# Edge passes of a graph-attention kernel: logit finishing on GpSimd, one scan of double length, all gathered rows added on VectorE

## The diff under test

GpSimd finishes a batch's logits, in its own program between the gathers. The factor 1 - SLOPE on the relu part is put into att beforehand, once per layer. The own-row maximum and the tile maximum of each super are held side by side, so that one scan over eight columns gives both the maximum with the own rows and the running maximum; the scan over four columns and the steps around it fall away. VectorE adds the gathered rows of all eight tiles of a batch, TensorE of none. TensorE's transposition of the logits is placed one super later.

```
-ADDS = NT + TILES * 3 // 4
+ADDS = COLS
...
+        peaks, held = RW[:, 3622:3623 + 2 * NSUP], RW[:, 3799:3799 + 2 * NSUP]
+        pairs = lambda r: r.rearrange("p (s t) -> p s t", t=2)
+        peak, hold = pairs(peaks[:, 1:1 + 2 * NSUP]), pairs(held)
...
             def gathers(k, table):
+
+                def finished_logits(i, b):
+
+                    at = span(i, 2 * SLOTS, UN * b, UN)
+                    pool.wait_ge(s_st, lin(i, 2 * SLOTS, COLS * k + NT + UN * (b + 1)))
+                    pool.sem_inc(s_pass, 1)
...
+                        r = Rt[:, span(i, 2 * SLOTS, UN * b + lo, hi - lo)]
+                        F.step(pool.tensor_tensor(r, r, al, ALU.add))
+                    settled()
+                    F.step(pool.tensor_tensor(Rt[:, at], Rt[:, at], Eat[:, at], ALU.add))
+                    settled()
+                    F.step(pool.tensor_copy(lp[:, 0:GT], Rt[:, at]))
+                    settled()
+                    F.step(pool.tensor_tensor(lrest, Rt[:, at], lp[:, 0:GT], ALU.subtract))
+                    settled()
+                    F.step(pool.tensor_copy(lp[:, GT:2 * GT], lrest))
+                    settled()
+                    pool.tensor_tensor(lp[:, 2 * GT:3 * GT], lrest, lp[:, GT:2 * GT], ALU.subtract).then_inc(s_lp, 1)
...
                         pool.sem_inc(s_pass, 1)
+                        if c % BAT == BAT - 1 and c > BAT:
+                            finished_logits(i, b - 1)
...
                 supers(None, TAIL, NSUP - TAIL)
+                finished_logits(None, BATCHES - 1)
...
                         if t >= 3:
-                            if t % 4 == 2:
-                                pe.wait_ge(s_st, lin(i, 2 * SLOTS, COLS * k + NT + t - 3))
-                            else:
-                                pe.wait_ge(s_zd, lin(i, 2 * SLOTS * 3 // 4, ADDS * k + NT + (t - 3) // 4 * 3 + (t - 3) % 4 + 1))
+                            pe.wait_ge(s_zd, lin(i, 2 * SLOTS, ADDS * k + NT + t - 2))
...
-                        last = mmul(b, eaT[:, span(i, SLOTS * 2 // 4 * P, t // 4 * P, P)], wez[:, t % 4, :], start=False, stop=t % 4 < 3)
-                        if t % 4 == 3:
-                            pe.wait_ge(s_g[c % SLOTS], lin(i, 32, arrived(k, c)))
-                            last = mmul(b, ident, ring[u][:, 0:D], start=False, stop=True)
-                        last.then_inc(s_z, 1)
+                        mmul(b, eaT[:, span(i, SLOTS * 2 // 4 * P, t // 4 * P, P)], wez[:, t % 4, :], start=False, stop=True).then_inc(s_z, 1)
...
                 def step(i, c):
+                    b = c // BAT - 1
                     if c < NSUP:
                         preactivation(i, c)
+                    if c % BAT == 1 and 0 <= b < BATCHES:
+                        transposed_logits(i, b)
                     if c >= LAG:
                         weighted_sum(i, c - LAG)
-                    b = c // BAT - 1
                     if 0 <= b < BATCHES:
-                        if c % BAT == 0:
-                            transposed_logits(i, b)
...
+                    dve.wait_ge(s_g[c % SLOTS], lin(i, 32, landed))
+                    for j in range(2):
+                        dve.wait_ge(s_st, lin(i, 2 * SLOTS, done + j - 1))
                         dve.wait_ge(s_z, lin(i, 2 * SLOTS, done + j + 1))
...
+                        v.tensor_tensor(zr[:, j, :], bank((2 * c + j) % 3), ring[(2 * c + j) % (2 * SLOTS)][:, 0:D], ALU.add).then_inc(s_zd, 1)
+                    for j in range(2):
+                        dve.wait_ge(s_zd, lin(i, 2 * SLOTS, done + j + 1))
+                        v.scalar_tensor_tensor(zr[:, j, :], zr[:, j, :], 0.0, att, ALU.max, ALU.mult,
                                                accum_out=Rt[:, span(i, 2 * SLOTS, 2 * c + j, 1)]).then_inc(s_st, 1)
...
-                        do(v.tensor_reduce(Ms[:, span(i, SLOTS, BAT * b + 2 * m, 2)], bank(3 + m).rearrange("p (s t) -> p s t", s=2), AX.X, ALU.max))
+                        do(v.tensor_reduce(hold[:, span(i, SLOTS, BAT * b + 2 * m, 2), 1], bank(3 + m).rearrange("p (s t) -> p s t", s=2), AX.X, ALU.max))
                     settle()
-                    do(v.tensor_tensor(Ms[:, at], Ms[:, at], Lf[:, at], ALU.max))
-                    settle()
-                    do(v.tensor_tensor_scan(Mrun[:, at1], reset[:, at], Ms[:, at], Mrun[:, span(i, SLOTS, BAT * b, 1)], ALU.add, ALU.max))
+                    do(v.tensor_tensor_scan(peaks[:, span(i, 2 * SLOTS, 2 * BAT * b + 1, 2 * BAT)], resets[:, at2], held[:, at2],
+                                            peaks[:, span(i, 2 * SLOTS, 2 * BAT * b, 1)], ALU.add, ALU.max))
                     settle()
...
-                    split([mps[:, :, p] for p in range(3)], Mrun[:, at1], mrest, s_md)
-                    do(v.tensor_tensor(pv, Mrun[:, at], reset[:, at], ALU.add))
-                    settle()
-                    do(v.tensor_tensor(pv, pv, Lf[:, at], ALU.max))
-                    settle()
-                    v.tensor_tensor(Af[:, at], pv, Mrun[:, at1], ALU.subtract).then_inc(s_as, 1)
+                    split([mps[:, :, p] for p in range(3)], peak[:, at, 1], mrest, s_md)
+                    v.tensor_tensor(Af[:, at], peak[:, at, 0], peak[:, at, 1], ALU.subtract).then_inc(s_as, 1)
...
-                        if c % BAT == 0:
-                            finished_logits(i, b)
```

More of the change, by code:

```diff
@@ L34 @@
 HS = 257
-STEPS_IN_BODY = 47
+STEPS_IN_BODY = 21
 XW = D + 4
@@ L225, in build @@
         Rt, Wt, Wn = RW[:, 3084:3084 + COLS], RW[:, 3270:3270 + TILES], RW[:, 3446:3446 + TILES]
[L226 to L230, removed]
+        peaks, held = RW[:, 3622:3623 + 2 * NSUP], RW[:, 3799:3799 + 2 * NSUP]
+        pairs = lambda r: r.rearrange("p (s t) -> p s t", t=2)
+        peak, hold = pairs(peaks[:, 1:1 + 2 * NSUP]), pairs(held)
+        lp, lrest = RW[:, 3976:3988].bitcast(BF16), RW[:, 3988:3996]
+        mp, mrest = RW[:, 3996:4002].bitcast(BF16), RW[:, 4002:4006]
+        lpT = RW[:, 4006:4070].bitcast(BF16)
         eaT = RW[:, 4096:4096 + TILES // 4 * 64].bitcast(BF16)
@@ L250, in build @@
         first = sb("first", [P, 4, NSUP])
-        reset, later, Ms = first[:, 0, :], first[:, 1, :], first[:, 2, :]
+        resets = first[:, 0:2, :].rearrange("p a s -> p (a s)")
+        reset, later, Af = pairs(resets)[:, :, 0], first[:, 2, :], first[:, 3, :]
         Lal = sb("Lal", [P, COLS])
@@ L380, in build @@
         s_pass = sem("s_pass")
+        s_pool = sem("s_pool")
         s_g = [sem(f"s_g{q}") for q in range(SLOTS)]
@@ L640, in _, with settled @@
                 scatter(i, True)
+            F = Steps(pool, s_pool)
+            def settled():
+                F.settle()
+                pool.sem_inc(s_pass, 1)
             def gathers(k, table):
+                def finished_logits(i, b):
+                    at = span(i, 2 * SLOTS, UN * b, UN)
+                    pool.wait_ge(s_st, lin(i, 2 * SLOTS, COLS * k + NT + UN * (b + 1)))
+                    pool.sem_inc(s_pass, 1)
+                    u0 = UN * b % (2 * SLOTS)
+                    for lo, hi in ((0, 3), (3, 6), (6, 8)) if u0 == 16 else ((0, 8),):
+                        if u0 < 16:
+                            al = XRT[:, XW * u0:XW * (u0 + UN)].rearrange("p (t d) -> p t d", d=XW)[:, :, D]
+                        else:
+                            region, r0 = ((XRT, XW * 16), (RW, 1536), (RB, 0))[lo // 3]
+                            al = region[:, r0:r0 + XW * (hi - lo)].rearrange("p (t d) -> p t d", d=XW)[:, :, D]
+                        r = Rt[:, span(i, 2 * SLOTS, UN * b + lo, hi - lo)]
[10 more added lines that the diff above has]
+                    pool.tensor_tensor(lp[:, 2 * GT:3 * GT], lrest, lp[:, GT:2 * GT], ALU.subtract).then_inc(s_lp, 1)
                 def indices(i, b, at):
@@ L669, in gathers @@
                 supers(None, 0, SLOTS)
-                with pool.Fori(0, LOOPS) as i:
+                with pool.Fori(0, LOOPS) as i, F.loop(i, LOOPS, 17):
                     supers(i, SLOTS, SLOTS)
                 supers(None, TAIL, NSUP - TAIL)
+                finished_logits(None, BATCHES - 1)
             for k in range(3):
@@ L942, in preactivation @@
                         t = 2 * c + j
-                        u, b = t % (2 * SLOTS), bank(t % 3)
+                        b = bank(t % 3)
                         if t >= 3:
-                            if t % 4 == 2:
-                                pe.wait_ge(s_st, lin(i, 2 * SLOTS, COLS * k + NT + t - 3))
-                            else:
-                                pe.wait_ge(s_zd, lin(i, 2 * SLOTS * 3 // 4, ADDS * k + NT + (t - 3) // 4 * 3 + (t - 3) % 4 + 1))
+                            pe.wait_ge(s_zd, lin(i, 2 * SLOTS, ADDS * k + NT + t - 2))
                         for part in range(3):
                             mmul(b, onehots(i, t, 1), xr3f[:, bass.ds(n * (3 * D) + part * D, D)], start=(part == 0), stop=False)
```

(42 more changed lines are left out.)

## The program it belongs to

```
xl = x @ Wl[k] + bl[k]
xr = x @ Wr[k] + br[k]
ef = ea2 @ We[k]
m = leaky_relu(xl[src2] + xr[dst2] + ef, 0.2)
logit = m @ att[k]
alpha = _segment_softmax(logit, dst2, n)     # max, exp, sum per destination
out = segment_sum(xl[src2] * alpha[:, None], dst2, num_segments=n) + b_out[k]
h = out + x
...                                          # layer norm of h, times gamma, plus beta
x = relu(h)
```

## Baseline

| | before |
|---|---|
| device time, median of 3 runs | 4218.74 us (4217.95 to 4226.67) |
| the profiled execution, time / span | 4220.87 / 4219.0 us |
| TensorE matmul, busy of the span | 3282.4 us (78%) |
| VectorE | 2298.2 us (54%) |
| ScalarE | 1068.3 us (25%) |
| GpSimd | 868.7 us (21%) |
| mean granted TensorE clock | 0.907 of full |
| the three edge passes | roughly from 600 to 1023, to 1590 and to 2175 us |

### One profiled run, no edit

One profiled execution on the slowest core, in us unless ns is written; L12 is line 12 of the kernel. 1 busy time (PEld: TensorE's weight loads), 2 busy tenths in 40 slices (PEclk: granted clock), 3 DMA queues, 4 the chain that ended last, 5 costly groups with the idle time before them and its releaser, 6 DMA issues.

```text
span 4219.0 us, 51019 instructions
## 1 busy us (share of the span) xinstructions
PE 3282.4 (78%) x12714; PEld 1833.7 (43%) x12848; DVE 2298.2 (54%) x5644; ACT 1068.3 (25%) x2453; POOL 868.7 (21%) x922
## 2 busy tenths in 40 slices
PE   5106669996799997799955999995559992998998
PEld 2003325554355553355533444442336542664444
DVE  5116688887688886888871000004566327653233
ACT  0005523333033331133321111111246402650000
POOL 5770024441244431344412000001000000000000
PEclk9659989998899998999986999997879996998899
DMA  3010034442244431344426888884210102000000
GB/s 74 2 33 0 0 112 115 108 109 65 65 115 109 108 91 48 108 109 110 107 59 226 321 308 307 307 305 137 96 51 1 47 3 93 1 28 23 20 30 34
DMA packets 145472, 420.26 MB, mean 100 GB/s; under 512 B 19361, under 2 KB 24200, under 8 KB 144521
## 3 DMA queue, kind: packets, MB, share of 16 engines
q1 hardware_dynamic: 93385, 262.69, 17.0%
q0 software_dynamic: 51760, 152.37, 13.8%
q10 hardware_dynamic: 144, 3.28, 0.2%
HBM read 387.91 MB, written 30.19 MB: 99 GB/s over the span
## 4 chain that ended last, share of the span: by engine, by line
PE 38%; DVE 10%; issue 6%; ACT 2%; DMA 1%; POOL 1%; DVEq 0%; POOLq 0%; SPq 0%; ACTq 0%; PEldq 0%
PE PS L1122 9%; PE PS L1201 5%; PE PS L1138 4%; PE PS L1238 3%; PE PS L1245 3%; PE PS L988 3%; DVE RO L1794 2%; PE PS L950 2%; ACT RB L896 2%; PE PS L1211 2%; DVE RB L1819 1%; DVE RO L1781 1%; DVE RO L1813 1%; PE PS L954 1%; PE PS L1096 1%
## 5 line engine op out<-in xcount | busy, mean ns | idle before, releaser
L665 POOL DMA_INDIRECT XRT<-xl_d,idxr x423 | 436.5, 1032 | 474.7 <-PE PS L988 375.7
L950 PE MATMUL PS<-XRT,RO 128*128 x1521 | 428.0, 389 | 51.6 <-issue 38.0
L1201 PE MATMUL PS<-RA,RB 128*128 128x257 f32 x1600 | 401.3, 395 | 59.6 <-DVE RB L1819 55.3
L988 PE MATMUL PS<-XRT,RW 128*128 128x257 f32 x1692 | 407.9, 382 | 23.3 <-DVE RA L1491 19.4
L988 PEld LDWEIGHTS PS<-XRT,RW 128*128 128x128 f32 x1692 | 317.4, 190 | 137.8 <-issue 64.4
L1201 PEld LDWEIGHTS PS<-RA,RB 128*128 128x128 f32 x1600 | 288.5, 191 | 172.2 <-DVE RB L1819 99.9
L1738 DVE TENSOR_TENSOR RA<-XRT,PS 128x512 f32<-128x512 f32 x54 | 37.1, 688 | 413.9 <-ACT XRT L833 413.9
L1419 DVE SCALAR_TENSOR_TENSOR RW<-RW,RB 128x512 f32<-128x512 f32 x396 | 261.6, 685 | 0.0
L1491 DVE SCALAR_TENSOR_TENSOR RA<-RA,RW,PS 128x514 f32 x264 | 198.0, 750 | 98.8 <-PE PS L988 84.5
L950 PEld LDWEIGHTS PS<-XRT,RO 128*128 (+1 forms) x1584 | 147.5, 99 | 202.6 <-issue 61.7
L776 ACT ACTIVATE RW<-RW 128x128 f32<-128x128 f32 x528 | 230.4, 483 | 0.6 <-ACT RW L770 0.2
(11 more groups left out here) (318 smaller groups left out, 4797.6 us busy)
## 6 DMA issues: line engine op xcount, KB each, us to landing
XRT<-in_L_ffn_w_down SPq DMA_DIRECT2D x27, 2048.0 KB, 12.1
RW<-in_L_ffn_w_gate SPq DMA_DIRECT2D x14, 2048.0 KB, 8.5
RW<-in_L_ffn_w_up SPq DMA_DIRECT2D x14, 2048.0 KB, 13.2
RA<-in_L_ffn_w_gate SPq DMA_DIRECT2D x13, 2048.0 KB, 8.8
RA<-in_L_ffn_w_up SPq DMA_DIRECT2D x13, 2048.0 KB, 13.4
XRT<-m_d SPq DMA_DIRECT2D x16, 640.0 KB, 9.0
RW<-in_L_ffn_W SPq DMA_DIRECT2D x16, 512.0 KB, 4.6
xl_d<-RA SPq DMA_DIRECT2D x6, 1290.0 KB, 6.2
```

The costliest lines, as they stand in the source:

```text
L665: pool.indirect_dma_start(ring[u % (2 * SLOTS)], None, table, bass.IndirectOffsetOnAxis(ap=index, axis=0)).then_inc(s_g[c % SLOTS], 16)
L950: mmul(b, onehots(i, t, 1), xr3f[:, bass.ds(n * (3 * D) + part * D, D)], start=(part == 0), stop=False)
L988: last = mmul(bank(5 + half, HS), wring[:, t % 4, :], ring[t % (2 * SLOTS)][:, HS * half:HS * half + HS], start=(j == 0), stop=(j == 1))
L1201: last = mmul(bank(4 * (g % 2) + j, C + 1), wts[c % 3][:, j * P:j * P + P], hx4[:, s, h, :], start=(s == 0), stop=(s == NT - 1))
```

## On the chip

The kernel now needs 2.9% less time.

The changed kernel took 4097.67 us (median of 4 runs, 4096.9 to 4098.86), the kernel before 4220.84 us beside it: ratio 0.9707, 95% interval 0.969 to 0.9724. That is 123 us less. The forecast was 4140 us, 78 us less, with 4105 as its lower end: the direction was right, the size too small.

A forecast was written before the change was run, and what follows sets the result against it. TensorE was taken to bound the edge passes: 22 batches x 3 layers x 1.4 = 92 us, less 10 for starts and drains, less a few for end batches, about 78 us off 4218.7, giving 4140 us, between 4105 and 4180.

The forecast's parts named there:

- the direction: Whole kernel: faster by over 0.2%, chance 0.9; within 0.2%, 0.03; slower, 0.07.
- 22 batches x 3 layers: Three edge passes: every batch gains 1.4 us, 22 batches x 3 layers x 1.4 = 92 us before deductions.
- the ways to the other side: GpSimd's chain takes 6 us or more, TensorE waits over 1.7 us per batch, about 4240 us; slower had chance 0.07.
- starts, drains and the batches at the ends: Pass ends: 10 us off the gain for GpSimd's exposed chain, a few more for batches not at steady pace.
- TensorE sets the pace: Edge passes: TensorE, busy 187.6 us of 200, bounds the batch; two identity matmuls fewer save 1.72 us per batch.
- VectorE comes close under TensorE: Edge passes: VectorE gains 1.3 us of adds, loses 1.5 and 0.6, ending 0.8 us lighter per batch.
- 0.2 to 0.4 us for waits between the two: Each batch: TensorE and VectorE wait for each other over three PSUM banks and one pair of sum banks.
- my starting batch of 18.13: Edge passes: a batch of four supers takes 18.13 us before, between starts of logit finishing; predicted about 16.7 after.
- GpSimd's chain hides: Six to eight operations, about 0.19 us each, perhaps 2 to 3 us per batch, hidden as TensorE asks one super later.

## Afterwards

### Why the prediction had the right sign and too small a gain

The measured gain was 123 us, from 4220.8 to 4097.7; the forecast was 78, to 4140.

**Main cause of the outcome.** Two things shortened the three edge passes. First, each ordinary batch (four supers, eight tiles of 128 edges; 22 in a pass) went from a mean of 18.4 us to one of 17.0, since TensorE no longer adds gathered rows and VectorE got rid of enough small steps to take them over. Second, VectorE's loop, which holds three batches and turns back to its start five times in each pass, became shorter, from 380 to 385 instructions to 309 to 315, and in two of three passes it now lies so that it can turn back without a stop. The kernel before lost 3.3 us at each of 15 turns (its long batches had a mean of 21.5 us, the ordinary one in their place 18.1), the changed kernel 14 us in all. From the two traces: 66 x 1.4 = 92 us for the batches and 15 x 3.3 - 14 = 36 us for the turns, 128 us together; the remaining 5 us belong to the batches at the ends of the passes, which gained less (the first of a pass from 16.2 to 14.9 us on average, the last from 15.8 to 15.2). Some 10 of the 50 us that the turns cost before are TensorE's clock: behind seven of the 15 it was granted 0.50 for some 3 us, and these batches took 22.2 us, the others 20.8.

The runs draw the line a little otherwise. Without any stop, the kernel before with VectorE's passes written out took 4148.3 us and the changed kernel, with its code moved, 4083.7: 64.6 us for the work that the change saves. The loop had cost the kernel before 74.5 us and its stops cost the changed one 14. Between the two accounts lie the 24 us by which writing-out shortened the ordinary batches; what the loop costs the changed kernel beside its stops was not run.

**The step that failed** was "22 batches x 3 layers" times one batch. I measured one batch of 18.13 us in the second pass, found TensorE without a long wait in it, and took it for all of them. It lay between two turns. 15 batches took 20.6 to 22.3 us, with VectorE idle for 2.3 to 2.5 us inside them. The starts of one instruction that comes once per batch, over a whole pass, would have shown this. The 200 us over which I had read TensorE's busy time held three turns, and some 7 of its 12.4 us without work there were waits behind them. Nothing in the sum or among the ways to the other side spoke of the turns. Of the 45 us that the forecast was short, they are 36; the other 9 are what it took off for starts, drains and the batches at the ends, 14 us, where 5 were lost.

**That the idle comes from where the code lies** is shown by three runs. Cut VectorE's program from its start into stretches of 128 instructions. With nothing but semaphore increments put ahead of the passes, so that each of the three loops of the changed kernel touched three such stretches, it took 4083.7 us and had no idle. With increments that put all three over four stretches, it took 4145.8 us and had the idle, VectorE doing nothing for some 2.5 us with nothing to wait for, at all 15 turns. The kernel before, with VectorE's passes written out straight, took 4148.3 us where it had taken 4222.8. In six kernels with loops, 18 loops in all, the idle was there in all eight loops that touched four stretches and in none of the ten that touched three. The Trainium skill (Runtime: NRT & Kernel Launch, Instruction fetch mechanics) says that the sequencer streams instructions in blocks by its own DMA queue, and that a taken branch to a target outside the blocks at hand stops it until a DMA brings them. The traces agree: the instruction queue carried 131 packets with 15 such turns, 82 with 5, and 58 with none, some 5 for each turn, and over four turns without the idle it carried none. The Trainium skill puts the window, in the same section, at two blocks of 256 instructions for an engine like VectorE. That doesn't fit: no single offset of the program against two such blocks lets all 18 loops turn and stop as they did, while three stretches of 128 do, counted from the start of the program. Here the measurement decides.

**That TensorE sets the pace** was right. With the two identity matmuls per batch put back into the changed kernel, TensorE was busy in 254.9 of 260 us, batches took 17.8 to 18.8 us again and the kernel 4153.2 us, 55.5 more. VectorE had it easier there than in the kernel before, with GpSimd finishing the logits, and it brought nothing: the kernel before without stops took 4148.3. In the changed kernel TensorE no longer sets the pace alone, as the next point shows.

**That VectorE comes close under TensorE** was right, and closer than thought. I worked out 16.4 us of TensorE's own work and added 0.2 to 0.4 us for waits between the two. The kernel before without turns needs 18.0 us per batch at a TensorE that is almost always busy; less the 1.72 us of the matmuls this is 16.2, and the changed kernel takes 17.0. So the waits are 0.7 us. This was hidden in the forecast, since my starting batch of 18.13 was also too short, the mean between turns being 18.4; the two errors cancelled, and the gain of 1.4 us per ordinary batch came out right by luck. That VectorE's load counts here is shown: with the logit finishing back on VectorE, and its loops placed so that no turn stops, batches took 17.5 to 18.1 us and the kernel 4134.2 us, against 4083.7 with GpSimd finishing.

**That GpSimd's chain hides** was right. It takes 2.9 us, within the forecast 2 to 3, and TensorE, which asks for the result one super later, waits for it only ahead of each pass's first batch, 1.2 us. The way to the other side, a chain of over 6 us, didn't come about. The 10 us allowed for starts and drains were not needed: from one pass's last scan to the next pass's first it took 176.2 and 177.0 us, against 179.0 and 176.5 before.

### What to carry to other kernels

Before a batch is multiplied by the number of batches, list the starts of one instruction that comes once per batch over the whole stage; a long one that comes back every so many batches points to a loop's turn. Here an idle of 2.5 us at a turn, released by "issue", with packets on the instruction queue that grow with the turns, was a reload of the loop's code, and the loop cost more (74.5 us) than the work that the change saved (64.6): make the body shorter, shift it, or write it out. Where a second engine is nearly as busy as the first, relief of one pays in full only with relief of the other: of the two here, one by itself brought nothing, the other 14 us, and both together 65.

### What the runs showed of the hardware that was not expected

- VectorE turned back over a loop of 309 to 355 instructions without a stop where it touched three aligned stretches of 128 instructions, and stopped for 2.3 to 2.7 us, each time, where it touched four. Ten loops of the first kind, and eight of the second, of 309 to 385 instructions.
- A stop of about 2.5 us on VectorE, with TensorE's clock at 1.00 throughout, made the batch over the turn 2.4 to 2.7 us longer in the changed kernel's second pass, 3.0 to 3.5 us with the same work and the loops moved over four stretches, and only 1.0 us with the identity matmuls on TensorE, where VectorE had slack.
- After TensorE had waited 1.5 us and soon again 0.9 at a turn of the kernel before, the granted clock fell to 0.50 for some 3 us at seven turns of 15 and stayed at 1.00 at the others, with waits as long; with the loops moved over four stretches, behind waits of 2.1 to 2.4 us, it fell at nine of 15. In the changed kernel, behind waits of 1.55 us, it fell at none of five. A fall made the batch some 1.4 us longer.
- Putting 136 semaphore increments into VectorE's program, ahead of the second and third pass, made the kernel 14 us faster.
- GpSimd's operations on eight columns took 0.19 to 0.23 us each on average, except the fifth and the sixth of the chain, 0.45 and 0.37 us over all 66 batches (0.60 and 0.43 in the first pass), though they are as small.
